# Eight first loads moved from SyncE's queue to ScalarE's in a vision-transformer layer

## The chip, the cores and the metric

The kernel runs on the eight cores of one Trainium2 chip. Each core has five engines with instruction streams of their own: TensorE (PE; its weight loads are shown as PEld), VectorE (DVE), ScalarE (ACT), GpSimd (POOL) and SyncE (SP). They meet only at semaphores. Transfers between main memory and the core's on-chip memory are carried out by 16 DMA engines; an instruction on one of the engines' queues issues a transfer, and a semaphore counts its landing. Each core works on 8 of the 64 images and needs nothing of the other cores. The time is that of the slowest core, in microseconds.

## What is computed

One layer of a vision transformer, in 32-bit floats: patch embedding of 196 patches of 16 x 16 pixels into 192 values, class token and positions added; attention with 8 heads of 96 and a bias by distance; then a second attention with 12 heads of 64, normalised queries and keys, and gates that pick 2 of 10 routed heads. Cut to what matters here:

```
tokens = einsum('npd,hd->nph', patches(x), W) + b
h = concatenate([cls, tokens], axis=1) + pos_embed

x1 = layernorm(h)
logits = (x1 w_q)(x1 w_k)^T * 96**-0.5 + rel_emb[..., 0].sum(-1)[:, clip(j - i, -99, 99) + 99]
h = h + softmax(logits) (x1 w_v) w_o

x2 = layernorm(h)
q, k, v = x2 qkv_w + qkv_b ;  q, k = layernorm(q), layernorm(k)   # per head, with weights and biases
h = h + (gates(x2) * softmax(q k^T / 8) v) proj_w + proj_b
```

## The kernel before

Every engine has one stream, written out as a block (`@block.sync`, `@block.tensor`, and so on). After a setup of its own, each runs through a list that is sorted once from tables of due times (`SP_ORDER`, `PE_ORDER`, `ACT_ORDER`, `DVE_ORDER`, `POOL_ORDER`): per image the fills of the projection banks, and per head the score, the softmax, the transposing of the probabilities and the mixing. Nothing is reordered when it runs. An instruction waits for semaphores, and all behind it on its engine waits with it.

The 197 tokens of an image lie as two tiles of 99 and 98 rows. The image itself is loaded by six DMAs into `ximg` (`load_x`, L1219), 16 partitions each. ScalarE then copies three thirds of it (`x_thirds`, L1692), and 24 matmuls make the embedding (`embed`, L1366), whose two halves VectorE adds to the positions (`new_h`, L2010). Statistics, the power -0.5 on GpSimd, normalising and transposing follow.

The setup on **SyncE**, in this order: the token weights in two loads (L1223), the first image in six (L1219), then, after a wait for six of GpSimd's zeroings (`s_ident`), positions, token bias and class token in five (L1227 to L1229, semaphore `s_pos`), the distance embedding in three (L1232, `s_rel`), w_v in two (L1238), and w_q and w_k in eight each (L1244 and L1246). Then `SP_ORDER` begins: `write_distances` (L1261) waits for `s_ext` and writes the extended distances to main memory; behind it stand the small half of the feed-forward weights (`load_w2`, L1252 to L1255, into `late`), the seven loads that read the distances back, skewed, into `dist` (L1268), the large half of the feed-forward weights (into `qk`), the second image, the biases and the output weights.

**ScalarE** begins with two copies of transposed token weights (L1582), ahead of which the compiler puts its table load; then come `x_thirds` for the first image and the rounding of w_v, w_q and w_k (`w1_high`, L1591).

**VectorE** begins with its own two copies of token weights, then adds positions and biases (L1763, waiting for all of `s_pos`). Then come the first half of the distance sums (`sum_distances`, L1777, waiting for all of `s_rel`), `new_h` for both halves, the statistics, the low parts of w_v (`w1_low`, L1799), the second half of the distance sums, `normalise1`, and `extend_distances`, whose last instruction (L1791) signals `s_ext`. Later in its order stand `head_means` (L1813), which waits for the last of the small half of the feed-forward weights, and the first head's `maxes` (L1979), which waits for the distances.

**GpSimd** zeroes buffers, takes the power (L2102), centres the feed-forward weights (L2117), subtracts their rounded part (L1173) and then scales the probabilities of each head (L2108). **TensorE** has warm-up matmuls in its setup (L1341) that compute nothing that is used.

Of the kernel before, what the change touches and what calls it, by code (L numbers as in the profile page):

```python
# [26 lines left out]
DIM = 192  # L27
# [12 lines left out]
TILES = 2  # L40
HALF = PATCHES // TILES
ROWS = HALF + 1
COLS = TILES * ROWS
KEYS = (ROWS, HALF)
TOKENS = (slice(0, ROWS), slice(ROWS, SEQ))
# [829 lines left out]
REL_PARTS = [(0, 0, 128), (1, 0, 64), (1, 64, REL_1)]  # L875
# [108 lines left out]
def vit_kernel(nc, x, tok_w, tok_b, cls, pos, w_q, w_k, w_v, w_o, rel_emb, qkv_w, qkv_b,  # L984
# [3 lines left out]
    with ExitStack() as ctx:  # L988
        def sb(name, shape, dt=F32):
            return ctx.enter_context(nc.sbuf_tensor(name, shape, dt))  # L990
# [4 lines left out]
        def sem(name):  # L995
            return ctx.enter_context(nc.semaphore(name))
# [14 lines left out]
        posb = sb("posb", [ROWS, TILES, DIM])  # L1011
# [9 lines left out]
        h0 = [sb(f"h0_{p}", [ROWS, TILES, DIM]) for p in range(2)]  # L1021
# [57 lines left out]
        rel_rows = [st[:, REL_AT].rearrange("p (h d) -> p h d", h=AH) for st in (stage_a, stage_c)]  # L1079
# [11 lines left out]
        s_pos = sem("s_pos")  # L1091
        s_rel = sem("s_rel")
# [5 lines left out]
        s_ident = sem("s_ident")  # L1098
# [108 lines left out]
        N_ZEROED_EARLY = 3 + 3  # L1207

        @block.sync
        def _(sp):  # L1210
            row = lambda a: a.rearrange("(o n) -> o n", o=1)

            def load_x(img):

                for g in range(2):
                    for c in range(CHANNELS):
                        part = slice(2 * c * PATCH + g, 2 * (c + 1) * PATCH, 2)
                        w = SIDE - g * PW
                        sp.dma_start(ximg[part, :, 0:w], x_rows[img, c, :, :, g * PW:SIDE]).then_inc(s_x, 16)  # L1219
# [2 lines left out]
            for half in range(2):  # L1222
                sp.dma_start(wtok_rows[:, half, :], tok_w[half * 96:(half + 1) * 96, :]).then_inc(s_wload, 16)  # L1223
            load_x(0)
            sp.wait_ge(s_ident, N_ZEROED_EARLY)
            for t in range(TILES):
                sp.dma_start(posb[0:KEYS[t], t, :], pos[TOKENS[t], :]).then_inc(s_pos, 16)  # L1227
                sp.dma_start(h0[0][1 - t:KEYS[t], t, :], row(tok_b).to_broadcast([HALF, DIM])).then_inc(s_pos, 16)
            sp.dma_start(h0[0][0:1, 0, :], cls).then_inc(s_pos, 16)  # L1229

            for i, a, b in REL_PARTS:
                sp.dma_start(rel_rows[i][a:b, :, :],  # L1232
                             rel_emb[:, 128 * i + a:128 * i + b, :, 0].rearrange("h r d -> r h d")).then_inc(s_rel, 16)
            for n, (k, w) in enumerate(((2, w_v), (0, w_q), (1, w_k))):
                for dst, a, b in ((stage_a, 0, 128), (stage_c, 128, DIM)):
                    to = dst[0:b - a, STAGED_AT[k]]
# [98 lines left out]
        def _(pe):  # L1335
# [70 lines left out]
            def fill(img, name):  # L1406
# [18 lines left out]
                elif name[0] == "x2t":  # L1425
                    pe.wait_ge(s_xn[1], img + 1)
                    ins = transpose_x(bank, 1)
                elif name[0] == "v1":
                    _, r, c = name
                    if (r, c) == V1_PARTS[0]:  # L1430
                        if img == 0:
# [4 lines left out]
                                  slice(2 * AH * AD + c * VCHUNK, 2 * AH * AD + (c + 1) * VCHUNK))  # L1436
                elif name[0] == "qk2":
                    _, r, c = name
                    if (r, c) == QK2_PARTS[0]:
                        if img == 0:  # L1440
# [4 lines left out]
                elif name[0] == "v2":  # L1445

                    _, r, c = name
                    n = VCHUNK + c * GATES_W
                    ins = rows_by(bank[0:ROWS, 0:n], 1, w2, r, slice(QK_W + c * VCHUNK, QK_W + c * VCHUNK + n))
# [126 lines left out]

        @block.scalar
        def _(act):

            for n in range(0, PW // 2, 2):  # L1580
                act.wait_ge(s_wtok_t, n + 1)
# [588 lines left out]
```

## Time and profile before

| what | value |
|---|---|
| time, median of 3 runs | 597.09 us (597.02 to 597.16) |
| the profiled execution: time | 595.55 us |
| the profiled execution: span of its slowest core (core 3) | 593.7 us |
| spans of all eight cores | 592.1 to 593.7 us |
| PE busy | 556.3 us, 94% |
| ACT busy | 415.1 us, 70% |
| DVE busy | 380.7 us, 64% |
| POOL busy | 261.3 us, 44% |
| packets on the queue of issued transfers (q1) | 26657, 19.17 MB |

A span runs from a core's first to its last instruction; the execution's time has 1.85 us more around it. Rows of the timeline begin with start and duration in us, then engine, line, operation, what it writes and reads, and in brackets the idle time of the engine ahead of it and what ended that. "SPq" is the issuing of a transfer by SyncE; its duration is that of the issue and not of the transfer. "DMA share" is the mean busy share of the core's 16 DMA engines, and may be a little above 1 where packets overlap.

### The profile page before, as it was taken

How to read it: one execution, taken by the hardware profiler on the slowest of the kernel's cores; microseconds unless marked ns; L12 is line 12 of the kernel's file. 1: busy time of each engine (PE TensorE's matmuls, PEld its weight loads, DVE VectorE, ACT ScalarE, POOL GpSimd, SP SyncE). 2: the span in 40 equal slices, each digit the busy share in tenths (PEclk: the TensorE clock that was granted, in tenths of full speed). 3: DMA queues.
4: the chain of work that ended last, by engine and by line, in shares of the span. 5: the costliest groups of instructions: out<-in, count | busy, mean ns of one | idle time of the engine just before them, and what ended most of it. 6: DMA issues, size and time to landing. Idle time of an engine off the chain costs nothing.

```text
span 593.7 us, 12277 instructions; the slowest of 8 cores (592.1 to 593.7 us)
## 1 busy us (share of the span) xinstructions
PE 556.3 (94%) x3894; PEld 479.0 (81%) x3894; DVE 380.7 (64%) x1289; ACT 415.1 (70%) x1248; POOL 261.3 (44%) x240
## 2 busy tenths in 40 slices
PE   5876889999999999999999999999999999999686
PEld 5865778888899877987899778988898888977565
DVE  1735667866586657655785657676676668658741
ACT  3336846897678667797858867788768778885382
POOL 3006433733382427532562326433472348446341
PEclk9886899999999999999999999999999999999798
DMA  8799430040004000040003100030000000000000
GB/s 157 143 127 188 120 81 2 1 81 2 1 2 84 10 1 2 2 92 1 1 2 75 18 2 1 11 81 2 2 2 12 2 1 1 11 2 2 10 2 12
DMA packets 26721, 19.95 MB, mean 34 GB/s; under 512 B 10694, under 2 KB 26075, under 8 KB 26465
## 3 DMA queue, kind: packets, MB, share of 16 engines
q1 hardware_dynamic: 26657, 19.17, 16.3%
q8 instruction: 32, 0.52, 0.4%
q14 instruction: 32, 0.26, 0.1%
HBM read 17.75 MB, written 1.41 MB: 32 GB/s over the span
## 4 chain that ended last, share of the span: by engine, by line
PE 78%; ACT 6%; SPq 5%; DVE 4%; issue 3%; POOL 3%; DMA 1%; POOLq 0%; ACTq 0%; DVEq 0%
PE bank_q L1388 18%; PE bank_t L1527 9%; PE bank_q L1459 7%; PE bank_c L1542 7%; PE bank_s L1516 6%; PE bank_s L1505 6%; PE bank_c L1553 6%; PE bank_q L1366 5%; PE bank_q L1477 5%; PE bank_q L1395 5%; PE bank_q L1468 3%; ACT prob L1655 2%; ACT ximg L1692 1%; DMA late<-in_L_ffn_wg_w 1%; SPq L1244 1%
## 5 line engine op out<-in xcount | busy, mean ns | idle before, releaser
L2108 POOL TENSOR_TENSOR prob<-prob,rec 99x394 f32<-99x394 f32 x160 | 146.8, 922 | 214.6 <-DVE rec L2003 135.3
L1664 ACT ACTIVATE probt<-bank_t 99x396 f32<-99x396 f32 x160 | 77.5, 500 | 31.5 <-PE bank_t L1527 26.9
L1655 ACT ACTIVATE prob<-bank_s,negmax 99x197 f32<-99x197 f32 x192 | 79.5, 426 | 19.2 <-DVE negmax L1989 16.8
L2102 POOL TENSOR_TENSOR ss<-ss,eps_pow 99x12 f32<-99x12 f32 x32 | 73.8, 2313 | 43.2 <-DVE ss L1900 43.0
L1527 PEld LDWEIGHTS bank_t<-ident,prob 99*99 99x99 f32 x640 | 73.1, 168 | 15.5 <-issue 6.8
L1527 PE MATMUL bank_t<-ident,prob 99*99 99x99 f32 x640 | 81.9, 257 | 3.8 <-POOL prob L2108 3.8
L1989 DVE TENSOR_REDUCE negmax<-bank_s 99x2 f32<-99x394 f32 x96 | 51.7, 564 | 31.9 <-PE bank_s L1516 29.1
L1655 ACT ACTIVATE prob<-prob,negmax 99x197 f32<-99x197 f32 x128 | 57.4, 451 | 11.4 <-DVE negmax L1985 10.0
L1979 DVE CUSTOM_DVE_ANT_0 prob<-bank_s,dist 99x197 f32<-99x197 f32 x128 | 41.4, 360 | 22.6 <-PE bank_s L1505 10.8
L1642 ACT ACTIVATE late<-bank_q,aff 128x198 f32<-128x198 f32 x96 | 44.5, 521 | 14.8 <-PE bank_q L1468 14.2
L1542 PE MATMUL bank_c<-probt,values 99*96 99x198 f32 (+1 forms) x256 | 53.9, 335 | 0.7 <-ACT probt L1664 0.6
L1388 PE MATMUL bank_q<-w_lo_a,xh 128*99 128x512 f32 (+2 forms) x112 | 48.7, 435 | 3.9 <-DVEq L1197 3.7
L1516 PE MATMUL bank_s<-late 64*99 64x198 f32 x384 | 45.5, 356 | 4.7 <-ACT prob L1655 3.1
L1366 PE MATMUL bank_q<-wtok,ximg 128*99 128x192 f32 (+1 forms) x192 | 40.6, 369 | 7.7 <-ACT ximg L1692 7.7
L1867 DVE TENSOR_TENSOR qk<-bank_q,bqk 99x512 f32<-99x512 f32 x48 | 33.0, 688 | 20.6 <-PE bank_q L1388 20.0
L1366 PEld LDWEIGHTS bank_q<-wtok,ximg 128*99 128x99 f32 (+1 forms) x192 | 37.2, 262 | 10.4 <-issue 9.0
L1553 PE MATMUL bank_c<-probt,values 98*64 98x198 f32 (+1 forms) x384 | 43.5, 351 | 1.4 <-ACT probt L1664 1.4
L1542 PEld LDWEIGHTS bank_c<-probt,values 99*96 99x96 f32 (+1 forms) x256 | 38.4, 163 | 5.0 <-issue 2.3
L1505 PE MATMUL bank_s<-qkt 96*99 96x198 f32 x192 | 41.5, 341 | 0.3 <-ACT prob L1655 0.2
L1388 PE MATMUL bank_q<-w_hi_a,xl 128*99 128x512 f32 (+2 forms) x112 | 41.1, 367 | 0.0
L1388 PE MATMUL bank_q<-w_hi_c,xh 128*99 128x512 f32 (+2 forms) x112 | 41.1, 367 | 0.0
L1388 PE MATMUL bank_q<-w_lo_c,xh 128*99 128x512 f32 (+2 forms) x112 | 41.1, 367 | 0.0
(143 smaller groups left out, 1265.3 us busy)
## 6 DMA issues: line engine op xcount, KB each, us to landing
ximg<-in_x SPq DMA_DIRECT2D x24, 196.0 KB, 4.1
ximg<-in_x SPq DMA_DIRECT2D x24, 189.0 KB, 4.9
qk<-in_L_ffn_qkv_w SPq DMA_DIRECT2D x1, 1152.0 KB, 12.1
dist<-dist_ext SPq DMA_DIRECT2D x7, 148.0 KB, 7.2
bqk<-in_L_ffn_qkv_b SPq DMA_DIRECT2D x1, 594.0 KB
out<-h1b SPq DMA_DIRECT2D x8, 74.2 KB
out<-h1b SPq DMA_DIRECT2D x8, 73.5 KB
dist<-in_L_tok_W SPq DMA_DIRECT2D x2, 288.0 KB, 3.9
```

The source lines that it names most:

```text
L1366: ins = nc.tensor.matmul(bank[0:KEYS[r], 0:DIM], cols, wtok[:, w, :], start=(w == 0), stop=(w == TOK_W - 1))
L1388: ins = nc.tensor.matmul(bank_out, a[:, TILE_AT[t]], b[:, cols], start=(i == 0), stop=(i == len(tt) - 1))
L1505: ins = nc.tensor.matmul(bank_s[n % BANKS_S][0:ROWS, r * COLS:(r + 1) * COLS], q[:, TILE_AT[r]], k, start=True, stop=True)
L1516: ins = nc.tensor.matmul(bank_s[(n + a) % BANKS_S][0:ROWS, r * COLS:(r + 1) * COLS], qk[rows, 0, TILE_AT[r]], qk[rows, 1, :], start=True, ...
L1527: ins = nc.tensor.transpose(bank_t[n % BANKS_T][0:ROWS, kt_ * COLS + r * ROWS:kt_ * COLS + (r + 1) * ROWS], prob[n % 4][:, r, TILE_AT[kt_] ...
L1542: ins = nc.tensor.matmul(context_of(head.unit, slice(0, AD)), v1[head.img % 2][0:keys, kt_, head.i * AD:(head.i + 1) * AD], probt[n % PROB ...
L1553: ins = nc.tensor.matmul(context_of(head.unit, slice(a * FD, (a + 1) * FD)), v2[head.img % 2][0:keys, kt_, f * FD:(f + 1) * FD], probt[(n ...
L1655: ins = nc.scalar.activation(prob[n % 4][:, r, 0:SEQ], a, ACT.Exp, bias=negmax[n % 4][:, r:r + 1], accum_out=psumr[n % 4][:, r:r + 1])
L1664: nc.scalar.activation(probt[n % PROBTS][:, :, :].rearrange("p a n -> p (a n)"), bank_t[n % BANKS_T][0:ROWS, 0:2 * COLS], ACT.Copy).then_i ...
L1989: nc.vector.tensor_reduce(nm[:, 0:TILES], bank[0:ROWS, 0:2 * COLS] .rearrange("p (t k) -> p t k", t=TILES)[:, :, 0:SEQ], AX.X, ALU.max, ne ...
L2102: nc.gpsimd.tensor_tensor(b, a, eps_pow[0:ROWS, 0:n], ALU.pow).then_inc(done, 1)
L2108: nc.gpsimd.tensor_tensor(pr, pr, rec[n % 4][:, :].unsqueeze(2).to_broadcast([ROWS, TILES, SEQ]), ALU.mult).then_inc(s_prob, 1)
```

## The change

The eight loads of positions, token bias, class token and distance embedding, with the wait for GpSimd's zeroings ahead of them, are taken out of SyncE's block and stand, word for word, at the head of ScalarE's. Nothing else is changed; lines between the two places have numbers lower by 9 in the changed kernel, and those behind them higher by 1.

```
@@ SyncE's block @@
             load_x(0)
-            sp.wait_ge(s_ident, N_ZEROED_EARLY)
-            for t in range(TILES):
-                sp.dma_start(posb[0:KEYS[t], t, :], pos[TOKENS[t], :]).then_inc(s_pos, 16)
-                sp.dma_start(h0[0][1 - t:KEYS[t], t, :], row(tok_b).to_broadcast([HALF, DIM])).then_inc(s_pos, 16)
-            sp.dma_start(h0[0][0:1, 0, :], cls).then_inc(s_pos, 16)
-
-            for i, a, b in REL_PARTS:
-                sp.dma_start(rel_rows[i][a:b, :, :],
-                             rel_emb[:, 128 * i + a:128 * i + b, :, 0].rearrange("h r d -> r h d")).then_inc(s_rel, 16)
             for n, (k, w) in enumerate(((2, w_v), (0, w_q), (1, w_k))):
@@ ScalarE's block @@
         def _(act):
+            row = lambda a: a.rearrange("(o n) -> o n", o=1)
+            act.wait_ge(s_ident, N_ZEROED_EARLY)
+            for t in range(TILES):
+                act.dma_start(posb[0:KEYS[t], t, :], pos[TOKENS[t], :]).then_inc(s_pos, 16)
+                act.dma_start(h0[0][1 - t:KEYS[t], t, :], row(tok_b).to_broadcast([HALF, DIM])).then_inc(s_pos, 16)
+            act.dma_start(h0[0][0:1, 0, :], cls).then_inc(s_pos, 16)
+
+            for i, a, b in REL_PARTS:
+                act.dma_start(rel_rows[i][a:b, :, :],
+                             rel_emb[:, 128 * i + a:128 * i + b, :, 0].rearrange("h r d -> r h d")).then_inc(s_rel, 16)
 
             for n in range(0, PW // 2, 2):
```

SyncE's instructions at the start of the program, before (names: `posb` positions, `h_0` the first image's embedding, here biases and class token; `qk` and `values` are staging places of the weights):

```order
L1219 DMA ximg<-in_x 16x14x224 x3
L1219 DMA ximg<-in_x 16x14x216 x3
L1227 DMA posb<-in_L_tok_pos_embed 99x192
L1228 DMA h_0<-in_L_tok_b 98x192
L1227 DMA posb<-in_L_tok_pos_embed 98x192
L1228 DMA h_0<-in_L_tok_b 98x192
L1229 DMA h_0<-in_L_tok_class_token 1x192
L1232 DMA qk<-in_L_attn_rel_emb 128x8x96
L1232 DMA values<-in_L_attn_rel_emb 64x8x96
L1232 DMA values<-in_L_attn_rel_emb 7x8x96
L1238 DMA qk<-in_L_attn_w_v 128x8x96
L1238 DMA values<-in_L_attn_w_v 64x8x96
```

The same place on SyncE, now:

```order
L1219 DMA ximg<-in_x 16x14x224 x3
L1219 DMA ximg<-in_x 16x14x216 x3
L1229 DMA qk<-in_L_attn_w_v 128x8x96
L1229 DMA values<-in_L_attn_w_v 64x8x96
L1235 DMA qk<-in_L_attn_w_q 128x3x96
```

The eight loads are gone from it, and w_v follows the image directly. The first instructions of ScalarE, before (`wtok` token weights, `w_hi` rounded weights):

```order
L1577 UNCONDITIONAL_BRANCH [waits barrier_Pool_Activation_PE_DVE_SP_release]
L1582 ACT_TABLE_LOAD
L1582 ACTIVATE wtok<-bank_t 96x384 [waits s_wtok_t]
L1582 ACTIVATE wtok<-bank_c 96x384 [waits s_wtok_t]
L1692 ACTIVATE ximg<-ximg 32x196x2 [waits s_x]
L1692 ACTIVATE ximg<-ximg 32x196x2 x2
L1591 ACTIVATE w_hi_a<-qk 128x768 [waits s_stage1_v]
```

The first instructions of ScalarE, now:

```order
L1568 UNCONDITIONAL_BRANCH [waits barrier_Pool_Activation_PE_DVE_SP_release]
L1573 DMA posb<-in_L_tok_pos_embed 99x192 [waits s_ident]
L1574 DMA h_0<-in_L_tok_b 98x192
L1573 DMA posb<-in_L_tok_pos_embed 98x192
L1574 DMA h_0<-in_L_tok_b 98x192
L1575 DMA h_0<-in_L_tok_class_token 1x192
L1578 DMA qk<-in_L_attn_rel_emb 128x8x96
L1578 DMA values<-in_L_attn_rel_emb 64x8x96
L1578 DMA values<-in_L_attn_rel_emb 7x8x96
L1583 ACT_TABLE_LOAD
L1583 ACTIVATE wtok<-bank_t 96x384 [waits s_wtok_t]
L1583 ACTIVATE wtok<-bank_c 96x384 [waits s_wtok_t]
```

The table load, which stood first, is behind the eight issues now, and with it the two copies and the three of `x_thirds`.

## Rows read from the trace of the kernel before

**Rows 1.** Spans and mean granted clock, by core:

```profile
core 3: 593.7 us, clock 0.968
core 4: 593.5 us, clock 0.965
core 5: 592.1 us, clock 0.965
```

**Rows 2.** Timeline of SyncE's issues on core 3, start to L1261:

```profile
1.65 3.90 SPq L1219 DMA_DIRECT2D ximg<-in_x  x6
...
5.58 0.64 SPq L1227 DMA_DIRECT2D posb<-in_L_tok_pos_embed  x1
...
8.50 3.29 SPq L1232 DMA_DIRECT2D values<-in_L_attn_rel_emb  x2
...
12.27 4.55 SPq L1238 DMA_DIRECT2D values<-in_L_attn_w_v  x1
...
28.65 0.81 SPq L1261 DMA_DIRECT2D dist_ext<-probt  x1
```

**Rows 3.** Chain that ended last, 28 to 60 us: start, duration, what:

```profile
34.17 7.08 DMA late<-in_L_ffn_wg_w
...
41.27 1.75 DVE setup_mean L1813
...
43.30 2.90 POOL late L2117 x2
...
47.47 5.24 POOL w_lo_c L1173 x2
52.72 0.81 POOL prob L2108
```

**Rows 4.** Busy time by stretch, core 3; columns in the first line:

```profile
core 3: us, PE busy (x) PEld busy (x) DVE busy (x) ACT busy (x) POOL busy (x), PEclk, DMA share, GB/s
2.00:12.00 10.00, 7.08 (x48) 6.88 (x47) 2.21 (x4) 1.23 (x4) 4.72 (x8) 1.00 1.02 211
12.00:22.00 10.00, 7.83 (x33) 7.24 (x34) 3.51 (x10) 2.40 (x4) 0.00 (x0) 0.66 0.94 158
22.00:30.00 8.00, 6.23 (x54) 5.62 (x53) 7.27 (x20) 4.83 (x7) 1.28 (x1) 1.00 0.53 95
...
44.00:48.00 4.00, 0.00 (x0) 0.00 (x0) 0.00 (x0) 1.74 (x3) 2.72 (x3) 0.93 1.06 214
```

**Rows 5.** Timeline of core 3, all engines, the first 50 us:

```profile
0.74 1.28 ACT L1582 ACT_TABLE_LOAD   x1 [0.74 <-PEq L2159]
...
2.07 0.25 POOL L2096 MEMSET h<- 3x192 f32 x1
...
6.76 0.49 ACT L1582 ACTIVATE wtok<-bank_t 96x384 f32<-96x384 f32 x1 [4.74 <-PE bank_t L1350]
...
11.77 2.26 ACT L1692 ACTIVATE ximg<-ximg 32x392 f32<-32x392 f32 x3 [3.85 <-DMA ximg<-in_x]
...
14.16 7.06 PE L1366 MATMUL bank_q<-wtok,ximg 128*99 128x192 f32 x24 [5.08 <-ACT ximg L1692]
15.84 0.56 DVE L1763 TENSOR_TENSOR posb<-posb,h 99x384 f32<-99x384 f32 x1 [6.40 <-DMA h<-in_L_tok_class_token]
...
19.07 0.95 DVE L1777 TENSOR_REDUCE rel_sum<-qk 128x8 f32<-128x768 f32 x1 [1.55 <-DMA values<-in_L_attn_rel_emb]
...
21.27 0.36 DVE L2010 TENSOR_TENSOR h<-bank_q,posb 98x192 f32<-98x192 f32 x1 [0.86 <-PE bank_q L1366]
...
27.24 0.14 DVE L1791 COPY probt<-probt 8x1 f32<-8x1 f32 x1
...
48.05 0.37 DVE L1979 CUSTOM_DVE_ANT_0 prob<-bank_s,dist 99x197 f32<-99x197 f32 x1 [4.82 <-DMA dist<-dist_ext]
```

**Rows 6.** Timeline of core 4, 11 to 30 us:

```profile
13.56 2.27 ACT L1692 ACTIVATE ximg<-ximg 32x392 f32<-32x392 f32 x3 [5.19 <-DMA ximg<-in_x]
...
22.69 0.36 DVE L2010 TENSOR_TENSOR h<-bank_q,posb 98x192 f32<-98x192 f32 x1 [2.18 <-PE bank_q L1366]
...
28.66 0.14 DVE L1791 COPY probt<-probt 8x1 f32<-8x1 f32 x1
28.83 0.80 SPq L1261 DMA_DIRECT2D dist_ext<-probt  x1
```

**Rows 7.** Timeline of core 5, the same stretch:

```profile
27.31 0.80 SPq L1261 DMA_DIRECT2D dist_ext<-probt  x1
```

## The prediction

> **What bounds the kernel now.** I began with the spans of the cores: all eight lie within 1.6 us, core 3 is the longest with 593.7 us, core 4 has 593.5 and core 5 has 592.1 [rows 1]. TensorE is busy for 94% of the longest span, as the table of the profile has it, and the change touches only the setup, so I read the first 60 us. There the chain of waits is one line [rows 3]: the last of the feed-forward weight loads lands at 41.25 us, VectorE averages its heads, GpSimd centres and splits the weights until 52.7, and only then scales the first attention head, which TensorE needs for its first transposed probability. TensorE has nothing at all to do from 44 to 48 us [rows 4]. Beside it VectorE waits 4.82 us for the distances, which land at 48.05 [rows 5]; both waits come from loads that SyncE issues behind one point, L1261, the write of the extended distances.
>
> So the question is when SyncE passes L1261. Two things must be over: its own list of issues, and s_ext, which VectorE signals at the end of L1791. On core 3 VectorE is done at 27.24 + 0.14 = 27.38 [rows 5] and SyncE comes at 28.65 [rows 2]: SyncE is the later one, by 1.27 us. On core 4 VectorE is done at 28.80 and SyncE issues at 28.83 [rows 6]: there SyncE was waiting, and a shorter list is worth nothing. Core 5 issues at 27.31 [rows 7].
>
> What makes s_ext? On core 3 the second half of the embedding is added at 21.27 and s_ext follows 6.11 us later; on core 4 it is 22.69 and 28.80, again 6.11 us [rows 5, 6]. Everything between (statistics, rounding the first weights, the second distance sum, normalising, extending) stands in VectorE's fixed order. Ahead of it lies the embedding, which starts 2.39 us after the image has landed at 11.77 (the three copies of L1692, which ScalarE makes) and takes 7.06 us at mostly the lower clock, 1.2 GHz (mean granted clock 0.66 from 12 to 22 us) [rows 4, 5]. **The landing of the first image is therefore the head of the chain**, and it is a transfer.
>
> **The change, part by part.** *Taken from SyncE:* eight issues, from 5.58 to 11.79 us, 6.2 us, in which 3.29 us are the last two distance loads, mostly a stall of the queue [rows 2]. If all of it came back, SyncE would reach L1261 at 22.4; if the stalls only move to the loads of w_v (4.55 us for the second one already), at up to 28.65. Either way the gain ends at s_ext: at most 1.27 us on core 3, nothing on core 4.
>
> *Added to ScalarE:* the same eight issues ahead of its first work. It may begin when GpSimd has zeroed the first rows, 2.07 + 0.25 = 2.32 us [rows 5]. Six of them went from 5.58 to 8.50 us, 0.49 each [rows 2], so eight end near 6.2 us without a stall; with the stall of the row before, 2.32 + 6.2 = 8.5. The order of ScalarE now puts the table load (1.28 us) and the two copies of the token weights (0.49 each) behind them: 8.5 + 2.3 = 10.8. The next thing there is L1692, which waits for the image until 11.77, so this is hidden with about 1 us to spare; if the issues ended later than 9.5 us, each further microsecond would go into the embedding, as long as the image is not later still.
>
> *Moved among the transfers:* this is the term that decides. From 2 to 12 us the 16 DMA engines are busy all the time (share 1.02), and from 12 to 22 us still 0.94; only from 22 to 30 do they have room (0.53) [rows 4]. Before, the order was image, positions and biases, distance embedding, w_v, each behind the other in one queue: image at 11.77, positions at 15.84, distances at 19.07 [rows 5]. Now positions and distances (890 KB) are issued from 2.3 us on while SyncE still issues the image (1.65 to 5.55 us, 1155 KB), on the same engines that were already full. What they move before the image's last row comes out of the image's time. The bounds: nothing, if the image keeps its lead (landing at 11.77); and everything, if positions and distances go first: 19.07 - 11.77 = 7.3 us. No row of before shows two queues at work. I take the order of issue: the five loads of positions and biases are short and are issued in the middle of the image's six, so they pass ahead of its tail, while the distance loads come after it. Their price is the gap between the two landings, 15.84 - 11.77 = 4.1 us. That the nearest rows lead to a middle value, and not to zero, rests on the share of 1.02: there is no idle DMA time in which these 296 KB could hide.
>
> *What follows from it.* Image 4.1 us later; L1692, embedding, statistics, s_ext all 4.1 later. On core 4: L1261 from 28.83 to 32.9. On core 3: s_ext from 27.38 to 31.5, L1261 from 28.65 to 31.5, which is 2.8 later, since the 1.27 us of SyncE's lateness are gained. Behind the waiting SyncE stand the feed-forward weights, the distances, the second image and all biases; weights issued early (w_q, w_k) don't help, since nobody late waits for them. TensorE's own projections move too: they start up to 4.1 us later, but their middle wait for VectorE and ScalarE shrinks, and there are 4 us of emptiness from 44 to 48 to take up the rest [rows 4]. So L1261 stays the gate.
>
> How much of that reaches the end? From core 5 to core 4 L1261 is 1.52 us later and the span 1.4 us longer [rows 1, 6, 7]: 0.92. **The sum:** core 4, 593.5 + 0.92 x 4.1 = 597.3 (core 3: 593.7 + 0.92 x 2.8 = 596.3), against 593.7 for the longest now: +3.6 us. The profiled execution took 595.55 us, 1.85 more than its span, so it would be 599.1; the median of the three runs, 597.09, becomes **600.7**. With 2 to 5.5 us for the image's delay this case runs from 598.8 to 602.
>
> **The rivals.** *The image keeps its lead (not slower).* If two queues let the engines move more at once, or the image's rows are served first, the image lands where it did, SyncE comes early to L1261 and s_ext gates every core. Core 3 gains 1.27 x 0.92 = 1.2 us, core 4 nothing: the longest is 593.5, -0.2 us, 596.9; if core 4's late image were an accident of this execution, 595.9. With the image 1 us late it is 593.5 + 0.9 = 594.4, +0.7 us, 597.8. It decides below a delay of some 1.5 us. For it speaks that rows of the image are short and the engines reached only 211 GB/s from 2 to 12 us, but 214 at a share of 1.06 from 44 to 48 as well [rows 4]; against it that full share.
>
> *Equal shares by bytes.* Alternating evenly, the engines would have moved all 890 KB of ScalarE's loads before the 1155 KB of the image are through: the full 7.3 us. Core 4: 593.5 + 6.7 = 600.2, +6.5 us, 603.6. The Trainium skill ("DMA: Bandwidth & Descriptors", section on queues, rings and completion order) says that each engine goes round robin between the queues it has work for; and under "Issuing engines are not separate DMA queues" that issuing from several engines saves only sequencer time. No run here shows that yet. Against the full price speaks that an even alternation row by row would let 1344 rows pass beside the image's 1344: the 394 of positions and biases and 950 of the 1592 distance rows, 4.1 + 0.6 x 3.2 = 6.0 us.
>
> *ScalarE is held up.* If its last distance issue returns only when the queue has drained as far as it had for SyncE at the end of w_v's stall (12.27 + 4.55 = 16.8 us) [rows 2], table load and copies end at 19.1 and L1692 starts at 19.1, 7.3 us later than now on core 3 and 5.5 on core 4, where it starts at 13.56 [rows 6]. Core 3: 593.7 + 0.92 x (7.3 - 1.27) = 599.2, +5.5 us, 602.6.
>
> **How the numbers follow.** The forecast 0.56, the image's lead 0.22, equal shares 0.12, ScalarE held up 0.10. A run of this kernel can tell about 0.2%, 1.2 us, from no change: 595.9 to 598.3. Of the lead's 0.22, 0.06 fall below that, the rest is inside it; of the forecast about 0.01 ends inside. Faster 0.06, same 0.17, slower 0.77. The range reaches from 597.0 (leaving out the better half of the lead's case) to 603.2 (leaving out the worse half of the two dear ones).
>
> **What would show it.** The wait of L1692 for the image on every core: near 15.9 us on core 3 if I am right, at 11.8 if the image keeps its lead, at 19 in the dear cases (and then it matters whether the copies of the token weights end just ahead of it, which would mean ScalarE). The add of the embedding's second half and s_ext should keep their 6.11 us. SyncE should stand idle at L1261 on all cores, released by VectorE, from some time between 22 and 28 us on. Feed-forward weights should land some 12.6 us after L1261, as now (28.65 to 41.25). I am wrong if s_ext comes no later than 28 us, if the 6.11 us shrink, or if the loads behind L1261 land so much faster, with w_q and w_k out of the way, that they make up for a late start; no row prices that, and I left it out.

## The result, and the profile after

The changed kernel takes 601.41 us in the median of six executions (599.40 to 602.41), the kernel before 597.16 us in the median of five (597.02 to 597.85): ratio 1.0072, 95% interval 1.0056 to 1.0088, **slower by 0.7%**. Executions in which one die ran at a lower clock are left out here and below. The profiled execution took 599.4 us, with these spans (core, span, mean granted clock), which answer to [rows 1]:

```profile
core 0: 597.6 us, clock 0.963
core 1: 593.7 us, clock 0.968
core 2: 597.5 us, clock 0.960
core 3: 593.8 us, clock 0.966
```

Before, the eight cores lay within 1.6 us. Now core 1 and core 3 are where the longest core was before, and core 0 and core 2 are 5.5 and 3.9 us longer than they were. The timeline of core 0 in the changed kernel (start, duration, engine, line, operation; in brackets the idle time ahead and what ended it) shows the setup, and answers to [rows 2, 5]:

```profile
1.65 6.35 SPq L1219 DMA_DIRECT2D ximg<-in_x  x6
2.36 0.60 ACTq L1573 DMA_DIRECT2D posb<-in_L_tok_pos_embed  x1
...
5.39 5.07 ACTq L1578 DMA_DIRECT2D values<-in_L_attn_rel_emb  x2
...
10.49 1.28 ACT L1583 ACT_TABLE_LOAD   x1 [10.49 <-issue]
...
12.17 0.48 ACT L1583 ACTIVATE wtok<-bank_c 96x384 f32<-96x384 f32 x1
...
15.73 0.56 DVE L1764 TENSOR_TENSOR posb<-posb,h 99x384 f32<-99x384 f32 x1 [6.91 <-DMA h<-in_L_tok_class_token]
...
19.22 2.26 ACT L1693 ACTIVATE ximg<-ximg 32x392 f32<-32x392 f32 x3 [6.57 <-DMA ximg<-in_x]
...
27.55 0.36 DVE L2011 TENSOR_TENSOR h<-bank_q,posb 98x192 f32<-98x192 f32 x1 [1.68 <-PE bank_q L1357]
...
33.53 0.14 DVE L1792 COPY probt<-probt 8x1 f32<-8x1 f32 x1
33.70 0.84 SPq L1252 DMA_DIRECT2D dist_ext<-probt  x1
```

ScalarE is through with its issues at 10.46 us and with the copies of token weights at 12.65; then it stands idle for 6.57 us until the image lands at 19.22. From the second half of the embedding (27.55) to s_ext (33.67) it is 6.12 us. The image's six issues take 6.35 us, 3.97 on this core before; most of the stretch lies in the last of them, which begins at 5.31 us and returns at 8.00. SyncE stands at L1252 (the former L1261) and issues 0.03 us after s_ext. It does so on all eight cores; before it was late on cores such as core 3.

The same two places on every core, from the timelines of both kernels (image: start of ScalarE's copies, L1692 and L1693; gate: issue of the write of the distances, L1261 and L1252):

| core | image before | after | later by | gate before | after | span before | after |
|---|---|---|---|---|---|---|---|
| 0 | 12.53 | 19.22 | 6.7 | 27.58 | 33.70 | 592.1 | 597.6 |
| 1 | 12.28 | 14.35 | 2.1 | 27.50 | 29.39 | 593.3 | 593.7 |
| 2 | 11.80 | 17.63 | 5.8 | 28.36 | 32.94 | 593.6 | 597.5 |
| 3 | 11.77 | 14.32 | 2.6 | 28.65 | 29.50 | 593.7 | 593.8 |
| 4 | 13.56 | 14.77 | 1.2 | 28.83 | 30.22 | 593.5 | 594.7 |
| 5 | 12.13 | 18.10 | 6.0 | 27.31 | 32.31 | 592.1 | 596.7 |
| 6 | 12.09 | 17.58 | 5.5 | 27.89 | 31.98 | 593.1 | 596.2 |
| 7 | 11.82 | 15.03 | 3.2 | 27.41 | 30.56 | 593.0 | 595.2 |

The mean delay of the image is 4.1 us, but in two groups: cores 0, 2, 5 and 6 at 5.5 to 6.7, the others at 1.2 to 3.2. One core of each pair 0/1, 2/3, 4/5, 6/7 is late. Busy time by stretch shows a difference between them (columns in the first line), beside [rows 4]:

```profile
core 0: us, PE busy (x) PEld busy (x) DVE busy (x) ACT busy (x) POOL busy (x), PEclk, DMA share, GB/s
2.00:12.00 10.00, 6.44 (x48) 6.06 (x47) 2.21 (x4) 1.50 (x2) 4.74 (x8) 0.97 0.85 170
12.00:22.00 10.00, 0.37 (x1) 0.41 (x2) 2.53 (x7) 2.88 (x5) 0.00 (x0) 0.50 0.95 191
...
core 1: us, PE busy (x) PEld busy (x) DVE busy (x) ACT busy (x) POOL busy (x), PEclk, DMA share, GB/s
2.00:12.00 10.00, 7.71 (x48) 7.50 (x47) 3.10 (x7) 2.15 (x3) 4.72 (x8) 1.00 1.00 222
```

From 2 to 12 us core 0 moves 170 GB/s, core 1 222; before, all cores moved 200 to 221. So a late core's DMA engines not only serve other rows, they move less. The chain of waits of core 0 (start, duration, what) begins with the image's last load and is then that of [rows 3], some 5 us later:

```profile
5.31 13.89 DMA ximg<-in_x
...
33.70 0.84 SPq L1252
...
39.08 6.97 DMA late<-in_L_ffn_wg_w
46.07 1.76 DVE setup_mean L1814
...
48.10 2.90 POOL late L2118 x2
...
52.27 5.25 POOL w_lo_c L1173 x2
57.52 0.81 POOL prob L2109
```

The image's last load lands 13.89 us after its issue began; before, the longest of the six took 7.5 us on this core. Its issue returns 2.4 us later than before, so late issuing can be at most 2.4 of this core's 6.7 us. On core 3 the six issues end 0.3 us later than before and the image comes 2.6 us later: most of the delay lies in the transfers.

### The profile page after: what moved, and what is told of

It is laid out like the page before. It is cut to its first block, busy times and chain, and to the rows that moved or that the text cites. A ratio compares the mean times of both kernels' runs of the same rounds, so it can differ in the third digit from the quotient of the medians.

```text
span 597.6 us, 12277 instructions; the slowest of 8 cores (593.7 to 597.6 us)
## 1 busy us (share of the span) xinstructions
PE 554.0 (93%) x3894; PEld 476.5 (80%) x3894; DVE 380.8 (64%) x1289; ACT 414.6 (69%) x1248; POOL 260.0 (44%) x240
## 4 chain that ended last, share of the span: by engine, by line
PE 79%; ACT 6%; DVE 4%; DMA 3%; POOL 3%; issue 2%; SPq 2%; ACTq 0%; DVEq 0%
PE bank_q L1379 18%; PE bank_t L1518 9%; PE bank_q L1450 7%; PE bank_c L1533 7%; PE bank_s L1496 6%; PE bank_s L1507 6%; PE bank_q L1357 6%; PE bank_c L1544 6%; PE bank_q L1468 5%; PE bank_q L1386 5%; PE bank_q L1459 3%; DMA ximg<-in_x 2%; ACT prob L1656 2%; ACT ximg L1693 2%; DMA late<-in_L_ffn_wg_w 1%
## 5 line engine op out<-in xcount | busy, mean ns | idle before, releaser
L1518 PEld LDWEIGHTS bank_t<-ident,prob 99*99 99x99 f32 x640 | 73.7, 170 | 14.3 <-issue 7.4
L1643 ACT ACTIVATE late<-bank_q,aff 128x198 f32<-128x198 f32 x96 | 44.5, 521 | 14.3 <-PE bank_q L1459 13.7
L1357 PE MATMUL bank_q<-wtok,ximg 128*99 128x192 f32 (+1 forms) x192 | 37.9, 351 | 15.8 <-ACT ximg L1693 15.8
L1357 PEld LDWEIGHTS bank_q<-wtok,ximg 128*99 128x99 f32 (+1 forms) x192 | 35.1, 259 | 17.9 <-issue 17.1
## 6 DMA issues: line engine op xcount, KB each, us to landing
qk<-in_L_ffn_qkv_w SPq DMA_DIRECT2D x1, 1152.0 KB, 11.7
```

Source lines behind the costliest of these rows:

```text
L1357: ins = nc.tensor.matmul(bank[0:KEYS[r], 0:DIM], cols, wtok[:, w, :], start=(w == 0), stop=(w == TOK_W - 1))
L1518: ins = nc.tensor.transpose(bank_t[n % BANKS_T][0:ROWS, kt_ * COLS + r * ROWS:kt_ * COLS + (r + 1) * ROWS], prob[n % 4][:, r, TILE_AT[kt_] ...
```

## The experiments

The theory: transfers issued by ScalarE beside the image take DMA time from it, and everything behind s_ext follows. Rivals: ScalarE itself, w_v issued earlier by SyncE, or SyncE's list. Ratios are to the kernel before, run on the same chip, with 95% intervals.

### Holding the eight loads back until the image is there

```
 def _(act):
-    act.wait_ge(s_ident, N_ZEROED_EARLY)
-    ... (the eight issues)
+    def first_loads(): ... (the same)
...
                     x_thirds(a)
+                    if a == 0:
+                        first_loads()
```

> The changed kernel, but ScalarE issues the eight loads only behind its three copies of the first image, so none of them can run beside the image's transfer; SyncE still goes from the image to w_v directly. Sharing (ScalarE's loads take the 16 DMA engines from the image): the image lands at 11.8 to 13.6 us on the cores as in the kernel before, mean near 12.2 instead of 16.4; s_ext is back at 26.5 to 29 us if the distances land by 21 us; SyncE waits at the write of the distances on every core; time 596 to 597.5 us. Rival, w_v in the way (SyncE's freed queue puts w_v right behind the image, and that is what slows the image): it lands as late as in the changed kernel, 14 to 19 us, and the time stays at 600 us or more.

Measured: 602.34 us (four executions), ratio 1.0094 (1.0061 to 1.0126). The image is back at 11.2 to 12.9 us, mean 11.8 (before 12.2), so the delay does come from these transfers. The time did not come back, and there the expectation missed. The chain of core 3 says why:

```profile
4.95 6.48 DMA ximg<-in_x
...
15.03 10.44 DMA values<-in_L_attn_rel_emb
...
25.57 0.95 DVE rel_sum L1781
...
33.21 0.84 SPq L1252
...
38.63 7.43 DMA late<-in_L_ffn_wg_w
```

The distance embedding, now issued behind w_v and beside w_q, needs 10.44 us. The first distance sum starts at 23.8 to 25.7 us on the eight cores and has become the head of the chain; s_ext follows it by 7.6 us. Early on this queue the loads cost the image, late they are themselves the gate.

### Half of the loads each

Only the five loads of positions, bias and class token on ScalarE, the distances back on SyncE behind the image (here and below, what SyncE gets back is gone from ScalarE's block):

```
             load_x(0)
+            for i, a, b in REL_PARTS:
+                sp.dma_start(rel_rows[i][a:b, :, :], ...).then_inc(s_rel, 16)
```

> Only the five loads of positions, token bias and class token (296 KB) on ScalarE; the three distance loads stay with SyncE behind the image. Sharing priced by order of issue, as predicted: these five are the whole price, the image lands 4.1 us later in the mean, near 16.3 us, and the time is as in the changed kernel, 600 to 601.5 us. Sharing priced by DMA time (the share of all eight that passes ahead of the image's end): the image 1.5 to 3 us later, near 14 to 15 us, 598 to 600 us. Rival, w_v in the way: w_v is not right behind the image here, so the image lands near 12.2 us and the time is 597 us.

Only the three distance loads on ScalarE, positions and biases back on SyncE:

```
             load_x(0)
+            sp.wait_ge(s_ident, N_ZEROED_EARLY)
+            for t in range(TILES):
+                ... (positions and token bias) ...
+            sp.dma_start(h0[0][0:1, 0, :], cls).then_inc(s_pos, 16)
```

> Only the three distance loads (597 KB) on ScalarE, issued from 2.3 us on; the five others stay with SyncE behind the image. Sharing priced by order of issue: up to the gap of 3.2 us between the landings of positions and distances, since these now start among the image's issues: the image near 14 to 15.4 us, time 598.5 to 600 us. If positions alone are what costs (their many reads of one row of the token bias), the image stays near 12.2 us and the time at 597. Rival, w_v in the way: positions are right behind the image, so no delay either.

Measured: positions alone 599.46 us, ratio 1.0047 (1.0028 to 1.0067), mean image 15.04 (+2.8 us). Distances alone 599.33 us, 1.0040 (1.0024 to 1.0055), mean image 15.30 (+3.1 us). The prediction had put the whole 4.1 us on the positions and nothing on the distances. Each half alone costs about 3 us, and together they cost 4.1: the parts don't add, and 4.1 for the positions, which are issued here when they are in the changed kernel, is refuted. The distances alone are no test of the nothing that was put on them: without the five ahead of them they are issued from 2.35 us on, in the changed kernel from 4.9, so their 3.1 us is what they cost when they go ahead of the image's tail.

Again one core of each pair is late with the positions alone (0, 3, 5 and 6, at 15.8 to 16.0 us and 168 to 173 GB/s), and none with the distances alone (all 210 to 226 GB/s). The positions alone, on the first two cores:

```profile
core 0: us, PE busy (x) PEld busy (x) DVE busy (x) ACT busy (x) POOL busy (x), PEclk, DMA share, GB/s
2.00:12.00 10.00, 7.54 (x48) 7.34 (x47) 2.21 (x4) 2.26 (x3) 4.72 (x8) 1.00 0.89 173
core 1: us, PE busy (x) PEld busy (x) DVE busy (x) ACT busy (x) POOL busy (x), PEclk, DMA share, GB/s
2.00:12.00 10.00, 6.73 (x48) 6.54 (x47) 2.80 (x6) 2.26 (x3) 4.72 (x8) 1.00 0.99 216
```

By group, the image of the late cores comes at 15.9 us in the mean with the positions alone and at 18.1 in the changed kernel, that of the others at 14.1 and 14.6 (before, all eight: 12.2). So the distances behind them add 0.5 us where the core isn't late, and 2.2 where it is.

### w_v held behind the image

SyncE goes from the image directly to w_v; this puts a wait for the landed image between.

```
             load_x(0)
+            sp.wait_ge(s_x, 2 * CHANNELS * 16)
```

> The changed kernel, but SyncE waits until the first image has landed before it issues w_v; ScalarE's eight loads run beside the image as before. Sharing: the image lands as in the changed kernel, 14 to 19 us, mean near 16; w_v starts later, so the time is that of the changed kernel or up to 2 us more, 600.5 to 603.5 us. Rival, w_v in the way: with w_v held back the image lands near 12.2 us; its own lateness then costs under 2 us, 597 to 599 us.

Measured: 601.25 us in the median of three executions, ratio 1.0077 (1.0053 to 1.0101), mean image 16.2 (changed kernel 16.4). The earlier w_v isn't the cause. The groups are there again (cores 1, 3, 4 and 6 at 17.3 to 17.4 us, the others at 14.3 to 15.7).

### ScalarE issues behind the six of SyncE

One more wait puts ScalarE's issues at 6.1 to 7.0 us, when SyncE has issued the image.

```
             act.wait_ge(s_ident, N_ZEROED_EARLY)
+            act.wait_ge(s_wtok_t, 1)
```

> The changed kernel, but ScalarE begins its eight issues only after the first transposed token weights are there, near 6.7 us, when SyncE has issued the whole image (5.6 us in the kernel before). Sharing of the engines: the image is still under way for some 4 to 5 us and still loses time to them, but less: it lands 1 to 2.5 us later than before, near 13.3 to 14.8 us in the mean, and the time is 598 to 600 us. Rival, collision at the issues (ScalarE's issues slow SyncE's, so the image is issued late): SyncE's six image issues take 3.9 us again and the image lands near 12.2 us; 596.5 to 597.5 us.

Measured: 601.75 us (four executions), ratio 1.0085 (1.0062 to 1.0109); no expected time fits. The image's six issues take 3.9 to 4.0 us again, the last of them begins near 5 us, and the longest of its transfers takes 6.5 to 7.5 us from its issue (before 6.8 to 8.5, in the changed kernel 9.4 to 13.9), so the image is in place by some 12.5 us. The loads that ScalarE issues behind the image's last, while it is still under way, didn't delay it here; what costs is to be issued ahead of its tail. But the image isn't used when it is there. SyncE and ScalarE on core 0:

```profile
1.64 3.98 SPq L1219 DMA_DIRECT2D ximg<-in_x  x6
...
9.88 4.84 ACTq L1579 DMA_DIRECT2D values<-in_L_attn_rel_emb  x2
14.75 1.28 ACT L1584 ACT_TABLE_LOAD   x1 [14.75 <-issue]
16.04 0.49 ACT L1584 ACTIVATE wtok<-bank_t 96x384 f32<-96x384 f32 x1
16.43 0.48 ACT L1584 ACTIVATE wtok<-bank_c 96x384 f32<-96x384 f32 x1
16.93 2.27 ACT L1694 ACTIVATE ximg<-ximg 32x392 f32<-32x392 f32 x3
```

Its last two issues stall 4.84 us (6.24 on core 7), table load and token copies stand behind them, and the image's copies follow without a gap, on all eight cores: the rival "ScalarE is held up", which didn't decide the changed kernel, decides this one. Starting these issues 4 us later is enough for it.

### The bias rows alone put back

The groups appear in all four profiles in which ScalarE issues all five short loads from 2.3 us on, and in no other. Two of the five read one row of 768 bytes 98 times each. This kernel gives back those two alone.

```
             load_x(0)
+            sp.wait_ge(s_ident, N_ZEROED_EARLY)
+            for t in range(TILES):
+                sp.dma_start(h0[0][1 - t:KEYS[t], t, :], row(tok_b).to_broadcast([HALF, DIM])).then_inc(s_pos, 16)
```

> The changed kernel, but the two loads of the token bias (one row of 768 bytes, read 98 times by each) go back to SyncE, behind the image; positions, class token and distances stay at the head of ScalarE. In the changed kernel one core of each pair 0/1, 2/3, 4/5, 6/7 moved only 162 to 171 GB/s from 2 to 12 us (the others 211 to 222) and had its image at 17.6 to 19.2 us (the others 14.3 to 15.0). The same split stands in every profile where all five loads of positions, bias and class token start on ScalarE at 2.3 us, and in none of the others. Theory A, the repeated reading of the bias row early beside the image makes the split: all eight cores at 200 GB/s or more from 2 to 12 us, all images at 14 to 16 us, time 598.5 to 600.5. Theory B, the two position loads (or merely a short first load from the second queue) make it: one core of each pair still at 160 to 178 GB/s, with its image past 16.5 us, time 600 to 602.5. In both the longest core is the one with the latest image.

Measured: 598.79 us (nine executions), ratio 1.0034 (1.0014 to 1.0054). Busy time by stretch on the first two cores:

```profile
core 0: us, PE busy (x) PEld busy (x) DVE busy (x) ACT busy (x) POOL busy (x), PEclk, DMA share, GB/s
2.00:12.00 10.00, 7.44 (x48) 7.25 (x47) 2.22 (x4) 2.26 (x3) 4.72 (x8) 1.00 1.06 220
core 1: us, PE busy (x) PEld busy (x) DVE busy (x) ACT busy (x) POOL busy (x), PEclk, DMA share, GB/s
2.00:12.00 10.00, 6.45 (x48) 6.15 (x47) 2.21 (x4) 2.15 (x3) 4.72 (x8) 0.98 1.07 215
```

All eight cores move 210 to 220 GB/s and have their image at 14.6 to 16.1 us (mean 15.2, +3.0). The groups are gone, and about half of the loss with them (1.0072 to 1.0034). Positions are still early here, and with positions and biases alone on ScalarE (above) the groups were there without any distance load; so without the early bias loads there are no groups. Whether the bias loads would make them by themselves was not run. The image's delay has two parts: some 3 us here for sharing the engines with 745 KB (2.4 us on the cores of the changed kernel that aren't late), and more on one core of each pair for the early bias rows.

One part of the expectation missed: the longest core of this profile is core 7 (596.6 us), whose image comes at 14.64 us, one of the earliest. With differences of only 1.5 us between the images, other things decide which core ends last.

### What is queued behind the wait

One number in the table of due times puts the write of the distances behind the small half of the feed-forward weights, which needs no s_ext. First in the changed kernel, then in the one before.

```
 SP_ONCE = {
-    "write_distances": [-139.854],
+    "write_distances": [-80.0],
     "load_w2": [-81.647, -57.624],
```

> The changed kernel, but SyncE issues the small half of the feed-forward weights ahead of the write of the distances, so they no longer stand behind the wait for s_ext (which comes at 29.4 to 33.7 us in the changed kernel). The image still lands late. If the feed-forward weights alone are what made the late s_ext cost time (the chain as the profile names it), they land some 7 us earlier and the time falls to 596 to 598 us. If the distances, which need s_ext anyway, are as late as they are dear, the gain is 1 to 2 us only, 599 to 600.5 us.

> The kernel before with the same order: small half of the feed-forward weights first (issued from 28.6 us), the write of the distances behind it, some 2.3 us later than now. If the weights end last: they land 2 to 4 us earlier and the time falls by 1 us or so, near 596 us. If the distances end last: the write is later by 2 us and the time rises by up to 1.5 us, near 598 us.

> The kernel before with the small half of the feed-forward weights ahead of the write of the distances, a second time, with more rounds, since its first profile had spans of 587.2 to 591.0 us against 592.1 to 593.7 before. If the weights end last, as that profile has it: 592.5 to 595 us, 0.4 to 0.8% under the kernel before. If that profile was an accident: 596.5 to 597.5 us.

Measured: in the changed kernel 597.78 us (eight executions), ratio 1.0016 (1.0005 to 1.0028), with the image as late as ever (13.9 to 14.9 and 18.7 to 19.5 us, mean 16.8). The time stated for this case was met, but it would be wrong to read it as the change undone. The write and the read-back of the distances still start at s_ext, and they are what the chain of core 3 now goes through:

```profile
35.22 5.93 DMA dist_ext<-probt
...
43.91 7.17 DMA dist<-dist_ext
...
51.25 0.36 DVE prob L1980
```

In the kernel before, the same edit gives 592.77 and 594.59 us, and 593.32 us in the median of six further executions, ratio 0.9950 (0.9933 to 0.9966). On core 6, its longest, the distances land last too:

```profile
31.45 6.01 DMA dist_ext<-probt
...
40.23 7.35 DMA dist<-dist_ext
...
47.75 0.37 DVE prob L1979
```

The write is issued 3.8 us later on the one core than on the other (35.22 and 31.45) and the first use of the distances comes 3.5 us later. With this edit in both, the change costs 1.0016 / 0.9950 = 1.0066 (the two ratios are from different chips), about as much as without it (1.0072). So the weights behind the wait cost either kernel some 0.5%, and the change costs its 0.7% by whichever of the two ways is left.

What holds the write differs, though. In the changed kernel it is s_ext, as ever. In the kernel before s_ext comes at 27.27 us on core 6 and the write only at 31.45: there SyncE's own list, with the weights now in it, comes later than s_ext on all eight cores, by 0.9 to 4.2 us.

### The price of SyncE's list, without touching the image

In the kernel before, the last four loads of w_k are issued by ScalarE, beginning at 19 to 23 us, behind its rounding of w_v; then the same with the weights ahead of the write.

```
                     to = to.rearrange("e (c r) -> e c r", c=CHUNKS)
+                    if k == 1 and a == 128:
+                        continue
...
                     w1_high(i)
+                    if i == 0:
+                        last_wk()
```

> The kernel before, but the last four loads of w_k (96 KB) are issued by ScalarE behind its rounding of w_v, near 24 us, where the DMA engines have room; SyncE's list is 2.4 us shorter and no load is moved beside the image. Shortening SyncE's list is worth only its lateness against s_ext: the write of the distances moves to s_ext on every core (1.3 us earlier on core 3, nothing on the cores where SyncE waits already), time 596 to 597 us, the same within the measurement. Rival, SyncE's issues are the bound (the chain of waits names them all along): 2.4 us come back, 594.5 us.

> Both of the edits before in one, on the kernel before: four w_k loads by ScalarE near 24 us, and the small half of the feed-forward weights issued by SyncE from about 26.2 us, ahead of the write of the distances, which then comes near 28.5 us, no later than now. The weights land 2 to 4 us earlier and the distances no later: if the weights end last, 594.5 to 596 us; if the distances do, the time of the kernel before, 596.5 to 597.5 us.

> The same with four w_k loads issued by ScalarE, a second time. If SyncE's list is worth something once the weights no longer stand behind s_ext: 0.5 to 2 us under the kernel with the new order alone, 591 to 593.5 us. If not, the same as that kernel within 0.5 us.

Measured: the shorter list alone 595.92 us (seven executions), ratio 0.9989 (0.9972 to 1.0006), no difference that shows. The image stays at 11.7 to 13.1 us, and SyncE now waits at the gate on all eight cores, as here on core 3:

```profile
24.29 0.55 SPq L1248 DMA_DIRECT2D qk<-in_L_attn_w_k  x1
...
26.08 0.14 DVE L1805 COPY probt<-probt 8x1 f32<-8x1 f32 x1
26.25 0.82 SPq L1263 DMA_DIRECT2D dist_ext<-probt  x1
```

With the weights ahead of the write as well: ratio 0.9945 (0.9918 to 0.9971) from three executions, then 592.25 us and 0.9924 (0.9908 to 0.9939) from six. That is the best of all, 0.8% below the kernel before; how much of it the list adds to the reordering alone (0.9950) lies within what the intervals leave open.

## Why the prediction came out as it did

The direction, the gate and the mean delay came out; the way in which the delay's price was built, and its spread over the cores, did not. The time forecast was 600.7 us, 601.41 was measured, inside the range. (With 2 us for the image's delay its sum gives 598.7 us, not 598.8; nothing hangs on it.)

- **The gate and its head held.** Embedding to s_ext is 6.11 to 6.12 us on all cores, SyncE waits at the write on all of them, and the weights land 12.35 us after it on core 0 (33.70 to 46.05; forecast 12.6).
- **SyncE's list is worth nothing that shows while s_ext gates.** Forecast at most 1.27 us on core 3 and none on core 4; the experiment with w_k gives 0.9989 with 1 inside the interval. The Trainium skill, "DMA: Bandwidth & Descriptors", section "Issuing engines are not separate DMA queues", says that issuing from several engines saves only the sequencer's time and that the transfers interleave on the same 16 engines; this case's traces agree (the image some 3 us later with the distances alone, and with all but the bias rows).
- **"I take the order of issue" is the step that failed.** It put 4.1 us on the positions' five loads, the gap between two landings in one queue, and nothing on the distances, which were to come after the image's tail. Positions alone cost 2.8 us, and the distances behind them the other 1.3. That loads issued behind the image cost it nothing was nearly right: nothing shows when ScalarE issues all eight behind the image's last, and the distances add 0.5 us on the cores that aren't late. That the mean came out at 4.1 is luck, a coincidence of two errors: the cores that aren't late lost less (2.4 us), and on half of the cores a part was added that the prediction didn't have (5.9 us with it).
- **One delay for every core was the second miss.** "Image 4.1 us later" was applied to core 4, the one with the latest image. There it was 1.2 us; core 0 had 6.7 and became the longest. Core 3, forecast near 15.9 us, had 14.32. That the sum hit is luck as well, since the longest core of before was not the one that lost most: core 0 began 1.4 us shorter than core 4 and lost 5.5 us, which makes 597.6, where the forecast had 593.5 + 0.92 x 4.1 = 597.3 for core 4. Core 4 itself ended at 594.7.
- **The pass-through of 0.92, the share of the gate's delay that reaches the span, was a little high.** Over eight cores the gate moved by 27.1 us in all and the spans by 21.0, that is 0.78. On core 0 it is 5.5 of 6.1 (0.90), on core 3 0.1 of 0.85.
- **The rivals.** The image did not keep its lead. Equal shares (6.0 to 7.3 us) are near the late cores' delay, but not for that rival's reason: without the bias rows the sharing costs 3.0 on the mean. ScalarE held up was refuted for the changed kernel by its idle time ahead of the image (6.57 us on core 0, at least 3.43 on every core), and realised by starting its issues 4 us later.

Shown: that the transfers delay the image (held back, it is in time), that positions and distances share the blame, that the groups are gone without the early bias loads, and that the change costs about the same whether the weights or the distances come last behind the write. Not shown: why repeated reading of one row should slow one core of a pair, and in what order the engines took the rows of the two queues.

## What to carry to other kernels

Before a load is moved to a second queue, look at the DMA share of that stretch: where it is near 1 and the moved load is issued ahead of the tail of the transfer that heads the chain, that transfer pays for it; issued much later, the moved load can become the head itself. A shorter list of issues is worth nothing if the engine then waits at the same semaphore. Look instead at what stands behind a waiting instruction and doesn't need its wait; here one number in the order of issues brought 0.5% in the kernel before, while the moved loads cost 0.7%. And price such a change on every core, since the latest core decides and need not be the one that was latest before.

## What the runs showed of the hardware that was not expected

**Two loads of a repeated row, 147 KB in all, slowed the whole DMA of one core in each pair.** Wherever they were issued from ScalarE near 3 us, beside the image, one of 0/1, 2/3, 4/5 and 6/7 moved 162 to 176 GB/s from 2 to 12 us and the other 204 to 223; which one was not fixed (0, 2, 5, 6 in the profile of the changed kernel, 1, 3, 5, 7 with the weights first; in the second execution of the changed kernel cores 1 and 3, at 598.0 and 599.5 us, are longer than cores 0 and 2, at 594.6 and 593.1). Issued at 6 us or later, by either engine, no profile shows it (195 to 229 on all cores). The Trainium skill, "HBM Reference", section "Specifications (TRN2)", says that the two cores of a pair share the bandwidth of their memory. The grouping fits pairs, but 170 + 222 GB/s is less than the 201 + 212 that cores 0 and 1 moved together before, so no limit of bytes alone explains it.

**An engine with computing to do pays for a stalled issue.** ScalarE's last two issues took 5.07 us on core 0 of the changed kernel, where its first six took 0.3 to 0.6 each, and up to 6.24 when started later; whatever the engine had behind them, its table load included, waited.
